# W2 of the experts split into two halves during attention, and the down product made from the halves

## The diff under test

In attention, GpSimd takes W2 in 32 pieces of 128 partitions by 512 columns (8 experts, 4 pieces each): it copies a piece into an fp32r high half and subtracts that from the raw piece into a low half. SyncE loads the raw pieces and stores both halves in a DRAM tensor; iterations 7, 8, 12, 15, 16, 20, 23, 24 and 26 hold two pieces, fourteen others one, the rest none. The two slots for W2 now hold halves (2 MB an expert) and lie where the shared expert's hidden halves lay, so the first two experts are loaded once its last down product is done. In each block ScalarE casts the SiLU output to a high half, VectorE subtracts for the low half, and the down product is `three` in place of one float32 matmul for each of the 8 slices. The diff, cut to its core:

```diff
+        CW = 512
+        NPIECES = NE * NF * C // CW
+        W2_AT = [{0: 0, 1: 0, 4: 0, 5: 0, 6: 0, 12: 2, 20: 2, 26: 2}.get(n, 0 if n > 27 else 2 if n % PAIRS in (0, 7) else 1) for n in range(N)]
+        w2s = nc.dram_tensor("w2s", (2 * NE * P, NF * C), F32, kind="Internal").ap()
...
-        we2 = sb("we2", [P, 2, NF, C], F32, am)
+        w2_hi, w2_lo = (v[:, :, :].rearrange("p a n -> p (a n)").rearrange("p (r f c) -> p r f c", r=2, f=NF) for v in (aT_hi, aT_lo))
+        ph, pl = zg_hi[:, G - 2, :, :], zg_lo[:, G - 2, :, :]
...
                 def load_expert(e):
-                    sp.dma_start(we2[:, e % 2, :, :], w2[e].rearrange("(k p) n -> p k n", p=P)).then_inc(s["we_in"], 16)
+                    for half, home in enumerate((w2_hi, w2_lo)):
+                        sp.dma_start(home[:, e % 2, :, :].bitcast(F32), w2s[(half * NE + e) * P:(half * NE + e + 1) * P, :]
+                                     .rearrange("p (f c) -> p f c", f=NF)).then_inc(s[("we_in0", "we_in1")[e % 2]], 16)
+
+                def load_raw(c):
+                    if c >= 2:
+                        sp.wait_ge(s["p_lo_out"], 16 * (c - 1))
...
+                def store_halves(c):
+                    sp.wait_ge(s["p_hi"], c + 1)
+                    sp.dma_start(w2_cols(0, c), ph[:, c % 2, :].bitcast(F32)).then_inc(s["p_hi_out"], 16)
+                    sp.wait_ge(s["p_lo"], c + 1)
+                    sp.dma_start(w2_cols(1, c), pl[:, c % 2, :].bitcast(F32)).then_inc(s["p_lo_out"], 16)
...
-                sp.wait_ge(s["pv"], N)
-                for e in range(2):
-                    load_expert(e)
...
+                sp.wait_ge(s["yp"], G * GT)
+                sp.wait_ge(s["p_hi_out"], 16 * NPIECES)
+                sp.wait_ge(s["p_lo_out"], 16 * NPIECES)
+                for e in range(2):
+                    load_expert(e)
                 store(3)
...
+                def split_piece(c):
+                    pool.wait_ge(s[("p_in0", "p_in1")[c % 2]], 16 * (c // 2 + 1))
+                    if c >= 2:
+                        pool.wait_ge(s["p_hi_out"], 16 * (c - 1))
+                    nc.gpsimd.tensor_copy(ph[:, c % 2, :], praw[:, c % 2, :]).then_inc(s["p_hi"], 1)
+                    pool.wait_ge(s["p_hi"], c + 1)
+                    nc.gpsimd.tensor_tensor(pl[:, c % 2, :], praw[:, c % 2, :], ph[:, c % 2, :].bitcast(F32), ALU.subtract).then_inc(s["p_lo"], 1)
...
                         shared_lo("ws1", wv_raw, wv_lo, wv_hi, p - 2)
+                    for c in range(sum(W2_AT[:n]), sum(W2_AT[:n + 1])):
+                        split_piece(c)
...
+                def inner_lo(i):
+                    for h in range(2):
+                        q = slice(h * NF // 2, (h + 1) * NF // 2)
+                        dve.wait_ge(s["hh_hi_s"], 2 * i + h + 1)
+                        nc.vector.tensor_tensor(hh_lo[:, i % 2, q, :], hbT[:, i % 2, q, :], hh_hi[:, i % 2, q, :].bitcast(F32),
+                                                ALU.subtract).then_inc(s["hh_lo_s"], 1)
...
                         last.then_inc(s["hsilu"], 1)
+                        act.wait_ge(s["hsilu"], 2 * i + h + 1)
+                        q = slice(h * NF // 2, (h + 1) * NF // 2)
+                        nc.scalar.activation(hh_hi[:, i % 2, q, :], hbT[:, i % 2, q, :], ACT.Copy).then_inc(s["hh_hi_s"], 1)
...
-                    pe.wait_ge(s["hsilu"], 2 * (i + 1))
+                    pe.wait_ge(s["hh_lo_s"], 2 * (i + 1))
                     pe.wait_ge(s["we_ready"], e + 1)
...
                     for f in range(NF):
-                        last = nc.tensor.matmul(bank_y[:, 0:C], hbT[:, i % 2, f, :], we2[:, bass.ds(slot, 1), f, :].rearrange("p a c -> p (a c)"),
-                                                start=f == 0, stop=f == NF - 1)
+                        last = three(bank_y[:, 0:C], lambda lo: (hh_lo if lo else hh_hi)[:, i % 2, f, :],
+                                     lambda lo: (w2_lo if lo else w2_hi)[:, bass.ds(slot, 1), f, :].rearrange("p a c -> p (a c)"), f == 0, f == NF - 1)
```

More of the change, by code:

```diff
@@ L65, in xattn_moe_kernel @@
         xall = sb("xall", [P, TILES, C], F32)
-        xrows = sb("xrows", [P, TILES, ROW], F32)
+        r = ExitStack()
+        xrows = sb("xrows", [P, TILES, ROW], F32, r)
+        r.close()
+        hh_hi = sb("hh_hi", [P, 2, NF, P], F32R)
+        hh_lo = sb("hh_lo", [P, 2, NF, P], F32R)
+        _xr = sb("xrows_rest", [P, TILES * ROW - 4 * NF * P], F32)
         w = ExitStack()
@@ L109, in xattn_moe_kernel @@
         reset = sb("reset", [P, NE, TILES], F32)
+        CW = 512
+        NPIECES = NE * NF * C // CW
+        W2_AT = [{0: 0, 1: 0, 4: 0, 5: 0, 6: 0, 12: 2, 20: 2, 26: 2}.get(n, 0 if n > 27 else 2 if n % PAIRS in (0, 7) else 1) for n in range(N)]
+        assert sum(W2_AT) == NPIECES
+        w2s = nc.dram_tensor("w2s", (2 * NE * P, NF * C), F32, kind="Internal").ap()
         slots = nc.dram_tensor("slots", (NBLK * P, ROW), F32, kind="Internal").ap()
@@ L129, in xattn_moe_kernel @@
         z.close()
+        zs = ExitStack()
+        zs_front = sb("zs_front", [P, (2 * (G - 1) - 1) * KC * GW], F32, zs)
+        praw = sb("praw", [P, 2, CW], F32, zs)
+        zs.close()
         zm = ExitStack()
@@ L173, in xattn_moe_kernel @@
                    ztp z_hi z_lo lgt lgc xb2 ws1_in ws2_in ws1_hi ws1_lo ws2_hi ws2_lo hp silu h_hi h_lo_pool h_lo_dve yp ysum outst
-                   rexp rdve rpre scat placed ebready b2in we_in we_ready xsT_p xsT_c g1 b1_c hsilu g2 yadd yw_s added nopped""".split()
+                   rexp rdve rpre scat placed ebready b2in we_in0 we_in1 we_ready xsT_p xsT_c g1 b1_c hsilu hh_hi_s hh_lo_s p_in0 p_in1 p_hi p_lo p_hi_out p_lo_out g2 yadd yw_s added nopped""".split()
         s = {n: sem(n) for n in names}
@@ L196, in xattn_moe_kernel @@
         hT_hi, hT_lo = aT_hi, aT_lo
+        w2_hi, w2_lo = (v[:, :, :].rearrange("p a n -> p (a n)").rearrange("p (r f c) -> p r f c", r=2, f=NF) for v in (aT_hi, aT_lo))
+        ph, pl = zg_hi[:, G - 2, :, :], zg_lo[:, G - 2, :, :]
+        NP = NF * C // CW
+        w2_cols = lambda half, c: w2s[(half * NE + c // NP) * P:(half * NE + c // NP + 1) * P, c % NP * CW:(c % NP + 1) * CW]
         sh = xg[:, :, :].rearrange("p t c -> p (t c)").rearrange("p (r n) -> p r n", r=2)
@@ L244, in load_expert @@
                 def load_expert(e):
-                    sp.dma_start(we2[:, e % 2, :, :], w2[e].rearrange("(k p) n -> p k n", p=P)).then_inc(s["we_in"], 16)
+                    for half, home in enumerate((w2_hi, w2_lo)):
[4 more added lines that the diff above has]
+                        sp.wait_ge(s["p_lo_out"], 16 * (c - 1))
+                    q = CW // C * (c % NP)
+                    sp.dma_start(praw[:, c % 2, :].rearrange("p (k n) -> p k n", n=C),
+                                 w2[c // NP].rearrange("(k p) n -> p k n", p=P)[:, q:q + CW // C, :]).then_inc(s[("p_in0", "p_in1")[c % 2]], 16)
+                def store_halves(c):
[3 more added lines that the diff above has]
+                    sp.dma_start(w2_cols(1, c), pl[:, c % 2, :].bitcast(F32)).then_inc(s["p_lo_out"], 16)
                 def store(g):
@@ L257, in _, with next_group @@
                     load_piece(i)
-                for g in range(1, G):
+                def next_group(g):
                     sp.wait_ge(s["mb"], g)
@@ L266, in _ @@
                     sp.dma_start(ctxb[:, :, :], ctx_v[:, g * GB:(g + 1) * GB, :]).then_inc(s["ctx_in"], 16)
[L267 to L273, removed]
+                next_group(1)
+                for c in range(2):
+                    load_raw(c)
+                sp.wait_ge(s["pad"], 2)
+                sp.dma_start(slots.rearrange("(b p) n -> p b n", p=P), padrow[:, :].rearrange("p (a n) -> p a n", a=1)
+                             .broadcast_to([P, NBLK, ROW])).then_inc(s["padded"], 16)
+                for n in range(N):
+                    for c in range(sum(W2_AT[:n]), sum(W2_AT[:n + 1])):
+                        store_halves(c)
+                        if c + 2 < NPIECES:
+                            load_raw(c + 2)
+                    if n % PAIRS == PAIRS - 1 and n // PAIRS + 2 < G:
+                        next_group(n // PAIRS + 2)
+                    if n == N - PAIRS:
+                        sp.wait_ge(s["vp"], 4 * G)
+                        sp.dma_start(cols(wv_raw, F), rows_v(ws1)).then_inc(s["ws1_in"], 16)
                 sp.wait_ge(s["qk_k"], N)
                 sp.dma_start(cols(wk_raw, C), rows_v(ws2)).then_inc(s["ws2_in"], 16)
-                sp.wait_ge(s["pv"], N)
-                for e in range(2):
-                    load_expert(e)
                 store(0)
@@ L290, in _ @@
                     sp.dma_start(xs[:, i, :], slots[i * P:(i + 1) * P, :]).then_inc(xs_in[i], 16)
-                store(3)
[L292 to L296, removed]
+                sp.wait_ge(s["yp"], G * GT)
[3 more added lines that the diff above has]
+                    load_expert(e)
+                store(3)
```

(17 more changed lines are left out.)

## The program it belongs to

```python
x = x + xattn(layernorm(x), ctx_1024, mask, Wq, bq, Wk, bk, Wv, bv, Wo, bo)   # 16 heads of 64
x = x + ffn(layernorm(x), Wg, W1, b1, W2, b2, Ws1, bs1, Ws2, bs2)

# ffn: 2048 tokens of 256, 8 experts of width 1024, each token goes to 2 of them
probs = softmax(x @ Wg)
vals, idx = top_k(probs, 2)
cw[token, idx] = vals / (sum(vals) + 1e-9)
act = silu(einsum('th,ehf->tef', x, W1) + b1)
y = einsum('tef,efh->teh', act, W2) + b2
out = einsum('te,teh->th', cw, y) + 0.1 * (silu(x @ Ws1 + bs1) @ Ws2 + bs2)
```

## Baseline

| what | value |
|---|---|
| time, median of 3 | 700.36 us |
| the profiled execution: its time, its span | 701.82 us, 700.1 us |
| TensorE busy, share of the span | 664.7 us, 95% |
| VectorE, ScalarE, GpSimd busy | 261.2, 307.0, 236.6 us |
| attention | about 0 to 312 us |
| shared expert | about 312 to 403 us |
| expert blocks | about 404 us to the end |
| granted TensorE clock, 500 to 550 us | 1.00 |
| DMA share and rate, 500 to 550 us | 0.78, 223 GB/s |
| a W1 load of 1 MB, issue to landing | median 6.1 us |
| a W2 load of 1 MB, issue to landing | median 6.8 us |

### Profiler output for the unedited kernel

The page is one execution under the profiler, slowest core; times in us unless marked ns, Lnnn a source line. Parts: engine busy times, 40 slices in busy tenths (PEclk is TensorE's granted clock), DMA queues, the critical chain, the costliest instruction groups (busy, mean ns, idle before and its releaser), DMA issues.

```text
span 700.1 us, 13250 instructions
## 1 busy us (share of the span) xinstructions
PE 664.7 (95%) x4681; PEld 581.8 (83%) x4681; DVE 261.2 (37%) x607; ACT 307.0 (44%) x1047; POOL 236.6 (34%) x256
## 2 busy tenths in 40 slices
PE   5998999999999998999999989999999999999993
PEld 4776797779687966789889989999999999999992
DVE  5368628762886186544631311111111111111110
ACT  3577616661756177434543433243333423333240
POOL 5455305330534046343577002221212212122221
PEclk9799999999999999799999999999999999999998
DMA  8670200010000102210184236768686878876730
GB/s 283 180 195 1 49 1 1 1 48 1 2 1 2 61 2 61 68 53 1 47 319 169 70 98 170 256 160 244 186 228 206 220 197 231 231 200 163 201 96 1
DMA packets 48764, 82.36 MB, mean 118 GB/s; under 512 B 6236, under 2 KB 35708, under 8 KB 48572
## 3 DMA queue, kind: packets, MB, share of 16 engines
q10 hardware_dynamic: 15392, 42.70, 19.1%
q1 hardware_dynamic: 26060, 30.00, 13.8%
q0 software_dynamic: 7248, 8.81, 7.2%
HBM read 65.56 MB, written 16.84 MB: 118 GB/s over the span
## 4 chain that ended last, share of the span: by engine, by line
PE 81%; DVE 10%; ACT 3%; issue 2%; DMA 1%; POOL 0%; SPq 0%; DVEq 0%; ACTq 0%
PE bank_s L1166 20%; PE bank_m L1180 19%; PE bank_s L984 4%; PE bank_o L1012 4%; ACT pr L777 3%; PE bank_m L212 2%; DVE pT L504 2%; PE bank_m L214 2%; PE bank_m L213 2%; PE bank_q L212 2%; PE bank_t L996 2%; PE bank_q L213 2%; PE bank_s L979 2%; PE bank_q L214 2%; PE bank_t L212 2%
## 5 line engine op out<-in xcount | busy, mean ns | idle before, releaser
L876 ACT ACTIVATE hbT<-bank_s,b_col 128x128 f32<-128x128 f32 x312 | 89.3, 368 | 178.8 <-PE bank_s L1166 161.3
L1180 PE MATMUL bank_m<-we,hbT 128*128 x624 | 141.2, 379 | 0.8 <-DVE yb L723 0.8
L1180 PEld LDWEIGHTS bank_m<-we,hbT 128*128 128x128 f32 x624 | 115.5, 190 | 15.3 <-issue 1.2
L334 POOL TENSOR_TENSOR pr<-pr,rsum 128x480 f32<-128x480 f32 x64 | 63.7, 996 | 158.0 <-DVE rsum L497 158.0
L777 ACT ACTIVATE pr<-bank_s,nmax 128x120 f32<-128x120 f32 x256 | 88.4, 371 | 50.9 <-DVE nmax L493 49.0
L723 DVE TENSOR_TENSOR yb<-bank_m,b_bc 128x256 f32<-128x256 f32 x39 | 16.6, 424 | 222.1 <-PE bank_m L1180 222.1
L423 POOL TENSOR_TENSOR nop<-nop 128x1 f32<-128x1 f32 x39 | 7.2, 185 | 231.2 <-DVE yw L728 231.2
L1166 PEld LDWEIGHTS bank_s<-xsT,w1b 128*128 128x128 f32 x608 | 70.8, 192 | 2.5 <-issue 1.5
L1166 PE MATMUL bank_s<-xsT,w1b 128*128 128x128 f32 x608 | 71.0, 275 | 1.3 <-ACT xsT L882 1.3
L424 POOL DMA_INDIRECT out_dram<-yw,xs x39 | 60.8, 1559 | 6.6 <-POOL nop L423 6.4
L777 ACT ACTIVATION_READ_ACCUMULATOR pr<-bank_s,nmax 128x1 f32 x256 | 55.5, 217 | 0.0
(11 more groups left out here) (248 smaller groups left out, 1334.5 us busy)
## 6 DMA issues: line engine op xcount, KB each, us to landing
w1b<-in_L_ffn_W ACTq DMA_DIRECT2D x18, 1024.0 KB, 6.1
wq_raw<-in_L_ffn_W ACTq DMA_DIRECT2D x9, 1024.0 KB, 5.6
wo_raw<-in_L_ffn_W ACTq DMA_DIRECT2D x9, 1024.0 KB, 5.8
we<-in_L_ffn_W SPq DMA_DIRECT2D x8, 1024.0 KB, 6.8
slots<-padrow SPq DMA_DIRECT2D x1, 5167.5 KB, 21.7
xs<-slots ACTq DMA_DIRECT2D x36, 132.5 KB, 2.4
xg<-in_x SPq DMA_DIRECT2D x4, 512.0 KB, 4.5
out_dram<-xall SPq DMA_DIRECT2D x4, 512.0 KB
```

The lines of the kernel that those rows point to most:

```text
L334: nc.gpsimd.tensor_tensor(pt, pt, rsum[:, n % 2, h, :].rearrange("p (t a) -> p t a", a=1).broadcast_to([P, GT, SK]), ALU.mult).then_inc(s[ ...
L876: last = nc.scalar.activation(hbT[:, i % 2, f, :], bank_h[h][:, c * P:(c + 1) * P], ACT.Silu, bias=b1_col[:, i % 2, f:f + 1])
L1180: last = nc.tensor.matmul(bank_y[:, 0:C], hbT[:, i % 2, f, :], we2[:, bass.ds(slot, 1), f, :].rearrange("p a c -> p (a c)"), start=f == 0, ...
```

## On the chip

The edit cost 0.94% of the run time.

The kernel became slower: 707.08 us (median of 10 runs, 705.1 to 709.62) against 700.39 us of the kernel before, beside which it was run (10 runs, 698.91 to 702.07). The ratio is 1.0094, with a 95% interval of 1.0075 to 1.0113. The profiled execution after has a span of 705.7 us.

A forecast was written before the change was run, and what follows sets the result against it. TensorE was taken to set the pace in the 39 expert blocks, from about 404 us to the end. The sum was 700.4 - 22.6 + 8, about 686 us, 8 in 10 between 678 and 696.

The forecast's parts named there:

- a gain of 22.6 us: In the 39 expert blocks, the down product falls from 3.46 to 2.88 us, saving 0.58 us a block, 22.6 us in all.
- 8 us of new costs: Estimated additions: 4 us from GpSimd's pieces in attention, 2 us at the first experts' halves, 2 us of block load waits.
- The 4 us for GpSimd's pieces in attention: In attention, pieces of about 2.5 us make some iterations late, so TensorE waits for the probabilities, 4 us in all.
- The 2 us for the start of the expert stage: First experts' halves are fetched only after the shared expert, 2 MB for the first; TensorE may wait about 2 us.
- the last term: In expert blocks, W1's margin shrinks from about 9.5 to 7.4 us and W2 bytes double: 2 us of waits.
- strongest way to the other side: GpSimd's pieces make 32 attention iterations late by over 0.8 us, 26 us in all: about 708 us; chance of slower 0.10.

## Looking back

### Why the prediction was wrong

The prediction was 686 us, made of a gain of 22.6 us and 8 us of new costs; it was 707 us.

The gain was right. The down product was said to fall from 3.46 to 2.88 us by the pace of the shared expert's matmuls; it fell to 2.91, the block from 7.25 to 6.62 us, and 36 blocks gained 22.5 us.

The 4 us for GpSimd's pieces in attention were wrong and harmless. A piece takes 1.93 us and not 2.5, GpSimd is ready in time even after two pieces, and the expert stage begins at 402.47 us in place of 403.19.

The 2 us for the start of the expert stage came out at 2.29 us, for another reason than the one given. The halves of the first experts were there in time. ScalarE's copy of the turned rows stood behind the cast of the hidden half, TensorE waited 1.99 us for it in place of 1.34, and its second up product then took 5.44 us in place of 3.81 (timeline of TensorE, before and then after):

```profile
409.52 3.81 PE L1166 MATMUL bank_s<-xsT,w1b 128*128 128x128 f32 x32 [1.34 <-ACT xsT L882]
```

```profile
409.45 5.44 PE L1239 MATMUL bank_s<-xsT,w1b 128*128 128x128 f32 x32 [1.99 <-ACT xsT L956]
```

The step that failed is the last term, 2 us of waits for loads in the blocks. It compared W1's usual landing with its margin and did not do the same for the token rows, a load of 132.5 KB in the same queue, which are asked for 1.06 us ahead of W1 and needed 3.05 us ahead of it; and it set no price on what follows a late load. That term measured 28 us. (W1 itself, landing in 8.2 us in the burst against a margin of 7.2, would have been late too, by less.) In an undisturbed block the rows are issued at 511.16 and their transposes would begin 5.2 to 5.4 us later; before the change they had 6.8 us (507.77 to 514.59). Two things cut it: blocks that are shorter by 0.63 us, and a wait and a cast that hold the issue back by about a microsecond. In the burst of 2 MB the rows land in 6.3 to 6.7 us, before the change, with 1 MB, in 3.0 to 4.7 us.

**The main cause of the slowdown: at each of six expert changes the 2 MB of halves fill the DMA engines (426 GB/s), the token rows land in up to 6.7 us with only 5.2 to 5.4 us from issue to use, and TensorE loses about 4.7 us: 1.3 for the rows, 1.2 until its next instruction comes through, about 1.5 (at the last change more) at a granted clock of 0.50 (1.2 of 2.4 GHz), and the rest in pieces that no wait names.** Over the six that is 28.0 us, more than the 22.5 us gained. Three runs show it. With 1 MB of the 2 MB left out, and all casts kept, the kernel took 682.0 us and waited for no rows. With all bytes kept and the rows asked for five blocks ahead, it took 685.4 us, and the second gap and the fall of the clock went as well; what was left was 4.9 us, 2.5 of it waits for W1. With the 2 MB put into the kernel before, where the rows have 6.8 us, it took 707.7 us against 700.9, about 1.25 us an expert change, TensorE stood for the rows at one change only, by 0.2 us, and its clock did not fall there. So the burst and the shorter margin make the loss together. That the 1.15 us is the sequencer's reading of registers and waits is argued from the profile's "issue" and from the down product's start, 1.6 to 1.8 us behind the landing of the rows with 2 MB in the burst and 1.67 to 1.73 us with 1 MB, wherever the rows landed 1.2 us or less ahead of their use; it was not tested alone.

A queue of one's own is no shelter: the rows are on ScalarE's queue, the halves on SyncE's. The Trainium skill, "DMA: Bandwidth & Descriptors", section "Queues, rings and completion order", says that each of the two queues has a ring, its list of work, on each of the same 16 DMA engines, and that an engine takes turns between rings packet by packet. The trace agrees that they share: after the change a row load takes 2.1 us outside the burst and 6.3 to 6.7 us in it, and 2.9 to 4.3 us when the burst on the other queue is halved. How the turns were shared out, no run here shows.

The prediction's strongest way to the other side, every attention iteration late by 0.8 us, did not happen; that its time of 708 us was met is luck, for the loss came by another road.

### What to carry to other kernels

When a load gets bigger, go through every other load that is in flight with it, the small ones first: for each, take the time from issue to use in the faster kernel, and the landing time it has in the largest burst of the kernel before. A faster block shortens every prefetch distance that is counted in blocks, so the distance is to be counted again in microseconds. A late load costs TensorE more than its lateness: here 1.3 us became 4.7 us. Being just in time is late already: here the rows had to land about 1.5 us ahead of their use (1.2 us was too little, 1.7 enough).

### What the runs showed of the hardware that was not expected

The cost of being late was nearly a step. In the kernel after, rows late by 1.37 us cost 4.5 us at that change; with the row load put ahead of the second cast, rows late by 0.9 to 1.2 us cost 4.2 to 4.4 us; in the kernel before with 2 MB in the burst, rows late by 0.2 us cost 1.7 us, and rows that came 0.6 us ahead of their use still cost 0.9 us (a block of 8.11 in place of 7.24 us) through the gap behind them. About 1.5 us of the step is the granted clock, which fell to about 0.5 in the first two and stayed at 1.00 in the third.

TensorE's clock fell after short gaps. Two gaps of 1.37 and 1.15 us, with 0.44 us of transposes between them, were followed by fp32r matmuls 0.21 us apart at a granted clock of 0.50; at the start of the stage a wait of 1.99 us was followed by an up product of 5.44 us, in windows of 0.52 and 0.63. Yet the length of a wait alone does not decide it. With rows and W1 asked for ahead of the casts, single waits of 1.94, 2.13 and 2.25 us were each followed by an up product of 3.81 us, which is full speed, and one of 2.53 us by one of 5.39 us. One of the three, in that run's timeline of TensorE:

```profile
551.83 3.81 PE L1239 MATMUL bank_s<-xsT,w1b 128*128 128x128 f32 x32 [2.13 <-ACT xsT L956]
```

What decides, these runs do not show. The Trainium skill, "TensorE: Matmul & The Clock Gate", section "Part 1: The HAM clock gate", names two levels of the clock, 1.2 and 2.4 GHz; the windows with a granted clock of 0.50 and 1.00 agree, and those between, such as 0.78 and 0.87, I read as windows in which the level changed.
